# Involution summed by DMA, and ScalarE ordered by TensorE's milestones

### Which function is being tuned?

```python
# layer 0, on the group-normalised image xn
y = w1 @ xn + b1                               # 256 -> 64 channels
y = depthwise_conv3x3(y, wd) + bd
w = (w2 @ y + b2).reshape(B, 16, 3, 3, H, W)   # nine weights per pixel and group
for kh in range(3):
    for kw in range(3):                        # the involution
        out += xp[:, :, :, kh:kh + H, kw:kw + W] * w[:, :, kh, kw][:, :, None]
x = x + out
# layer 1: x = x + linear_attention(groupnorm(x)), with softplus on q and k
```

### What does the change do?

GpSimd takes over the middle product, from a copy of its weights that ScalarE makes in SBUF (`w_mid`). VectorE writes the three upper products straight into one of three total buffers (`sums`), in two instructions, and starts with the side products. GpSimd adds one side product onto the total for odd pairs and two for even ones, and the three lower products are added by an accumulating DMA from SBUF to SBUF that GpSimd issues, 128 partitions x 2 rows x 3 KB. TensorE gathers the total (12 matmuls) and, directly, the middle product (4) and for odd pairs one side product (4); before it was 20 for each pair. For the first pair of a block the bias of the weights is copied into PSUM by ScalarE in place of a bias matmul. ScalarE's steps are put in another order. For the last but one pair GpSimd adds the lower products itself and VectorE takes the statistics from PSUM; the last pair is gathered directly in another order.

The removed lines of the rewritten functions are left out here, as those functions are printed above.

```diff
...
+SUM_BUFS = 3
+END_BANKS = (2, 3)
...
+sums = [prod[:, 2:BR, 0:KW, :], place[:, :].rearrange("p (s k c) -> p s k c", s=2, k=KW), prod[:, 0:2, 0:KW, :]]
...
     def involution():
+        def multiply_middle(q):
+            pool.wait_ge(mid_copied, q + 1)
+            pool.wait_ge(xt_evac, q + 1)
+            if q >= 2:
+                pool.wait_ge(last_used, q - 1)
+            here, r = q % 4 * 2, q % 2 * 2
+            nc.gpsimd.tensor_tensor(halves_first(prod[:, r:r + 2, 2 * KW - 1, :]),
+                                    w_mid[:, q % 2, :, :, :].unsqueeze(4).to_broadcast([P, 2, 2, GROUPS, GC // 2]),
+                                    halves_first(ring[:, here:here + 2, :]), ALU.mult).then_inc(mid_done, 1)
+        def add_products(q):
+            r, total = q % 2 * 2, sums[q % SUM_BUFS]
+            pool.wait_ge(mult_side, q + 1)
+            ins = nc.gpsimd.tensor_tensor(total[:, :, 0, :], total[:, :, 0, :], prod[:, r:r + 2, KW, :], ALU.add)
+            if q % 2 == 0:
+                pool.wait_ge(mult_above, q + 1)
+                ins = nc.gpsimd.tensor_tensor(total[:, :, 1, :], total[:, :, 1, :], prod[:, r:r + 2, KW + 1, :], ALU.add)
+            ins.then_inc(add_done, 1)
+            pool.wait_ge(mult_done, q + 1)
+            pool.wait_ge(add_done, q + 1)
+            nc.gpsimd.dma_start(total.rearrange("p r k c -> p r (k c)"), prod[:, r:r + 2, 2 * KW:TAPS, :].rearrange("p r k c -> p r (k c)"),
+                                accum_op=ALU.add).then_inc(sum_landed[q % SUM_BUFS], 16)
+        for q in range(PAIRS - 2):
+            multiply_middle(q)
+            add_products(q)
+        multiply_middle(PAIRS - 2)
+        pool.wait_ge(mult_done, PAIRS - 1)
+        total = sums[(PAIRS - 2) % SUM_BUFS]
+        nc.gpsimd.tensor_tensor(total, total, prod[:, 0:2, 2 * KW:TAPS, :], ALU.add).then_inc(end_added, 1)
+        multiply_middle(PAIRS - 1)
...
+    def middle_out(q):
+        act.wait_ge(w_ready, q + 1)
+        if q >= 2:
+            act.wait_ge(mid_done, q - 1)
+        nc.scalar.copy(w_mid[:, q % 2, :, :, :], middle_weights(q % 2)).then_inc(mid_copied, 1)
+    def keep_bias():
+        act.wait_ge(bias_mm, 1)
+        nc.scalar.copy(b2_all[:, :, :], tap_weights(1)[:, :, 0, :]).then_inc(bias_kept, 1)
+    def set_bias(s):
+        act.wait_ge(bias_kept, 1)
+        act.wait_ge(mult_done, 2 * s - 1)
+        act.wait_ge(mid_copied, 2 * s - 1)
+        nc.scalar.copy(tap_weights(0), b2_all[:, :, :].unsqueeze(2).to_broadcast([P, TAP_ROWS, 2, KW_W])).then_inc(bias_set, 1)
...
         def step(s, par):
+            if s == 0:
+                middle_out(0)
+                keep_bias()
+            if s > 0:
+                middle_out(2 * s)
+                if ahead(s, 2):
+                    normalise(s + 2, par)
+            if s > 1:
+                add_mean(s - 2, 1)
+            if s >= 0:
+                middle_out(2 * s + 1)
             if ahead(s, 1):
                 y_high_out(s + 1)
+            if s > 1:
+                sum_x1(s - 2, 1)
+            if ahead(s, 1) and s >= 0:
+                y_low_out(s + 1)
+                xt_out(s + 1, 1 - par, 0)
             if s == -1:
                 xt_out(0, 0, 0)
                 xt_out(0, 0, 1)
...
                 normalise(2, 0)
                 return
             if ahead(s, 1):
+                set_bias(s + 1)
             if s > 0:
+                add_mean(s - 1, 0)
+            if s > 1:
+                sum_x1(s - 2, 0)
             if ahead(s, 1):
                 y2_out(s + 1, 1 - par)
                 xt_out(s + 1, 1 - par, 1)
             if s == NB - 1:
                 clear_edge()
+                add_mean(s - 1, 1)
         block_steps(step)
+        for h in (1, 0):
+            sum_x1(NB - 2, h)
+        add_mean(NB - 1, 0)
...
         def products(s, par, pair):
+            q, r = 2 * s + pair, 2 * pair
+            total = sums[q % SUM_BUFS]
+            dve.wait_ge(mid_copied, q + 1)
             here = BR * par + r
             def ring_rows(start):
                 return row_pair(ring, start, (start + 1) % RING)
+            def multiply(into, taps, h, start, first=0):
                 return nc.vector.tensor_tensor(
+                    into.rearrange("p r k (g c) -> p r k g c", c=GC),
+                    tap_weights(pair)[:, h, :, first * GROUPS:(first + taps) * GROUPS].rearrange("p r (k g) -> p r k g", g=GROUPS).unsqueeze(4).to_broadcast([P, 2, taps, GROUPS, GC]),
                     ring_rows(start).unsqueeze(2).to_broadcast([P, 2, taps, CH]).rearrange("p r k (g c) -> p r k g c", c=GC),
                     ALU.mult)
+            def sides():
+                if q >= 2:
+                    dve.wait_ge(add_done, q - 1)
+                    if pair == 1:
+                        dve.wait_ge(last_used, q - 1)
+                return multiply(prod[:, r:r + 2, KW:2 * KW - 1, :], KW - 1, 2, here)
+            def wait_total():
+                if q >= SUM_BUFS:
+                    dve.wait_ge(inv_ready, 2 * (q - 2))
+                if q == 1:
+                    dve.wait_ge(wq_stored, 16)
+            def below():
+                if q >= 2:
+                    dve.wait_ge(sum_landed[(q - 2) % SUM_BUFS], 16 * ((q - 2) // SUM_BUFS + 1))
+                if q == PAIRS - 1:
+                    dve.wait_ge(edge_clear, 1)
+                else:
+                    dve.wait_ge(xt_evac, q + 2)
+                return multiply(prod[:, r:r + 2, 2 * KW:TAPS, :], KW, 1, here + 1)
+            above = (here - 1) % RING
+            if q == 0:
                 dve.wait_ge(xt_evac, 1)
+            if q == PAIRS - 1:
+                wait_total()
+                multiply(total, KW, 0, above).then_inc(end_first, 1)
+                sides().then_inc(end_side, 1)
+                below().then_inc(mult_done, 1)
+                return
+            if q == PAIRS - 2:
+                sides().then_inc(end_side, 1)
+                wait_total()
+                multiply(total, KW, 0, above).then_inc(end_first, 1)
+                below().then_inc(mult_done, 1)
+                return
+            sides()
+            wait_total()
+            multiply(total[:, :, 0:1, :], 1, 0, above).then_inc(mult_side, 1)
+            multiply(total[:, :, 1:KW, :], 2, 0, above, first=1).then_inc(mult_above, 1)
+            below().then_inc(mult_done, 1)
...
+        def last_stats(pair):
+            for h in range(HALVES):
+                ins = nc.vector.bn_stats(end_stats[:, h, 2 * pair:2 * pair + 2, :].rearrange("p n s -> p (n s)"),
+                                         ps[:, END_BANKS[pair], h * 2 * COLS:(h + 1) * 2 * COLS])
+            return ins
+        dve.wait_ge(end_gathered, 1)
+        last_stats(0).then_inc(end_counted, 1)
...
+                pe.wait_ge(mid_copied, 2 * s + pair - 1)
             if s == 0 and pair == 0:
                 pe.wait_ge(std_ready, 1)
             both = tap_weights(pair)
             taps = both.rearrange("p h r (w g) -> p h r w g", w=KW)
+            seeded = (s > 0) == (pair == 0)
+            if pair == 1 or s == 0:
+                ins = mm(both, inside_bf[:, :], b2_parts[:, :].rearrange("p (h n) -> p h n", h=TAP_ROWS).unsqueeze(2).to_broadcast([BIAS_ROWS, TAP_ROWS, 2, KW_W]),
+                         start=True, stop=(s == 0 and pair == 1))
+                if s == 0 and pair == 1:
+                    ins.then_inc(bias_mm, 1)
+                    pe.wait_ge(bias_kept, 1)
+            else:
+                pe.wait_ge(bias_set, s)
             at = 0
             for (kw, n), size in zip(W2_PARTS, W2_SIZES):
                 into = taps[:, 0:n, :, KERNEL_COLS.index(kw), :]
                 columns = w2_s[:, at:at + size].rearrange("p (h r g) -> p h r g", r=2, h=n)
                 at += size
+                ins = mm(into, y2[:, par, pair, KW - 1 - kw:KW - 1 - kw + COLS], columns, start=False, stop=(seeded or n == TAP_ROWS), skip_group_check=seeded)
             ins.then_inc(w_ready, 1)
+        def turn_rows(bank, source, taps, start=False, stop=False):
+            order = [(r, h, k) for r in range(2) for h in range(HALVES) for k in taps]
+            for r, h, k in order:
+                o = h * 256 + r * P
+                ins = mm(ps[:, bank, o:o + P], source[:, r, k - taps[0], h * P:(h + 1) * P], turns[:, KERNEL_COLS[k % KW], :],
+                         start=(start and (r, h, k) == order[0]), stop=(stop and (r, h, k) == order[-1]), is_transpose=True)
             return ins
+        def gather_middle(q, bank, taps=(2 * KW - 1,)):
+            pe.wait_ge(mid_done, q + 1)
+            r = q % 2 * 2
+            return turn_rows(bank, prod[:, r:r + 2, taps[0]:2 * KW, :], taps, start=(q < PAIRS - 1))
+        def gather_direct(q):
+            if q >= 2:
+                pe.wait_ge(x1_done, q - 1)
+            if q % 2 == 1:
+                pe.wait_ge(mult_side, q + 1)
+            gather_middle(q, INV_BANK + q % 2, (KW + 1, KW + 2)[1 - q % 2:]).then_inc(last_used, 1)
```

(125 more changed lines are left out.)

75 lines of the change are left out of this document (16 added, 59 removed).

### Where does the old version spend its time?

How to read it: one execution, slowest core, us unless ns; L and a number is a source line. 1 busy time by engine, 2 the same in 40 slices (tenths; PEclk the granted TensorE clock), 3 DMA queues, 4 the chain that set the end, 5 groups by cost and what they waited for, 6 DMA issues and landing times.

```text
span 784.2 us, 15109 instructions; the slowest of 8 cores (780.6 to 784.2 us)
## 1 busy us (share of the span) xinstructions
PE 697.4 (89%) x5622; PEld 575.5 (73%) x5622; DVE 667.4 (85%) x940; ACT 545.9 (70%) x1126; POOL 465.5 (59%) x272
## 2 busy tenths in 40 slices
PE   1005899999999999999986999999999999999997
PEld 0002698999999999999874777777777677777775
DVE  5777899999999999999989999999997455555555
ACT  0001477777777777777755887788778899999995
POOL 0500599999999999999963444334432445445443
PEclk9556999999999999999999999999999999999999
DMA  8991000000000000000007787778778356555653
GB/s 238 323 324 52 1 3 1 1 2 1 2 2 1 2 1 1 2 2 2 1 7 155 176 182 182 189 180 179 182 188 189 126 200 212 198 194 200 215 189 135
DMA packets 109679, 86.96 MB, mean 111 GB/s; under 512 B 70692, under 2 KB 87976, under 8 KB 109608
## 3 DMA queue, kind: packets, MB, share of 16 engines
q1 hardware_dynamic: 109608, 86.01, 39.4%
HBM read 35.39 MB, written 33.82 MB: 88 GB/s over the span
## 4 chain that ended last, share of the span: by engine, by line
PE 63%; DVE 22%; SPq 6%; issue 4%; DMA 2%; ACT 1%; POOL 1%; DVEq 1%; ACTq 0%; POOLq 0%
PE ps L1336 17%; PE ps L1473 11%; PE ps L1304 8%; PE ps L1522 7%; DVE arena L1046 6%; SPq L370 5%; DVE arena L1067 5%; PE ps L1330 5%; DVE ps L1074 5%; PE ps L1251 4%; PE ps L1534 3%; PE ps L1289 3%; DVE arena L1058 3%; DMA X<-x_in 2%; DVE arena L956 2%
## 5 line engine op out<-in xcount | busy, mean ns | idle before, releaser
L956 DVE TENSOR_TENSOR arena<-ps,arena 128x1536 f32<-128x1536 f32 (+1 forms) x192 | 291.8, 1571 | 4.3 <-PE ps L1330 3.9
L462 POOL TENSOR_TENSOR arena<-arena 128x512 f16<-128x512 f32 x64 | 74.4, 1162 | 117.0 <-DVE arena L1058 117.0
L449 POOL TENSOR_TENSOR place<-arena 128x1536 f32<-128x1536 f32 x32 | 110.8, 3464 | 55.0 <-DVE arena L956 55.0
L472 POOL TENSOR_TENSOR arena<-arena 128x512 f32<-128x512 f32 x64 | 81.2, 1270 | 98.6 <-ACT arena L713 98.6
L1336 PE MATMUL ps<-consts,arena 128*128 128x128 f32 x912 | 115.8, 275 | 1.5 <-DVE arena L956 1.0
L1336 PEld LDWEIGHTS ps<-consts,arena 128*128 128x128 f32 x912 | 100.8, 140 | 14.6 <-ACT X L585 10.8
L449 POOL TENSOR_TENSOR arena<-arena 128x1536 f32<-128x1536 f32 x31 | 107.7, 3475 | 5.7 <-DVE arena L956 5.5
L1452 PE MATMUL ps<-arena 128*128 128x258 f16 x768 | 96.0, 274 | 6.9 <-DVE arena L1080 1.2
L1441 PE MATMUL ps<-wk_parts,arena 128*128 128x256 f16 x756 | 92.8, 272 | 2.9 <-POOL arena L462 2.9
L1452 PEld LDWEIGHTS ps<-arena 128*128 128x128 f16 x768 | 69.0, 96 | 33.7 <-DVE arena L1080 23.0
L1473 PE MATMUL ps<-arena,place 128*128 128x512 f16 x384 | 88.4, 379 | 0.0
(11 more groups left out here) (175 smaller groups left out, 1377.7 us busy)
## 6 DMA issues: line engine op xcount, KB each, us to landing
x_store<-arena SPq DMA_DIRECT2D x64, 256.0 KB, 2.5
arena<-x_store SPq DMA_DIRECT2D x64, 256.0 KB, 3.1
out_dram<-X SPq DMA_DIRECT2D x31, 512.0 KB, 3.0
X<-x_in SPq DMA_DIRECT2D x13, 1024.0 KB, 25.3
X<-x_in SPq DMA_DIRECT2D x6, 512.0 KB, 16.9
arena<-arena SPq DMA_TRANSPOSE x64, 3.1
consts<-consts_in SPq DMA_DIRECT2D x1, 616.0 KB
out_dram<-X SPq DMA_DIRECT2D x2, 256.0 KB, 2.1
```

The lines of the kernel that those rows point to most:

```text
L449: nc.gpsimd.tensor_tensor(total, prod[:, rows, 0:KW, :], prod[:, rows, 2 * KW:TAPS, :], ALU.add).then_inc(sum_two, 1)
L462: nc.gpsimd.tensor_tensor(x_parts[:, u % X_SLOTS, 1, :, :, :].rearrange("p t h m -> p (t h m)"), xs[:, u % 2, :, :, :].rearrange("p t h m ...
L472: nc.gpsimd.tensor_tensor(q_sb[:, par, h, :], q_sb[:, par, h, :], q_act[:, par, h, :], ALU.add).then_inc(q_ready, 1)
L956: return nc.vector.tensor_tensor(prod[:, r:r + 2, tap:tap + taps, :].rearrange("p r k (g c) -> p r k g c", c=GC), tap_weights(pair)[:, h, ...
```

### What were the times without the change?

| | |
|---|---|
| time, median of 3 runs | 785.33 us (783.5 to 785.45) |
| the profiled execution | 786.14 us, span 784.2 us |
| TensorE matmuls busy | 697.4 us, 89% of the span |
| VectorE busy | 667.4 us, 85% |
| ScalarE busy | 545.9 us, 70% |
| GpSimd busy | 465.5 us, 59% |

### Faster or slower?

Change in run time: -1.6%.

| | before | after |
|---|---|---|
| time, median | 784.41 us (783.47 to 785.45, 4 runs) | 771.94 us (770.32 to 772.75, 4 runs) |
| ratio | | 0.9838, 95% interval 0.9814 to 0.9862 |
| span of the profiled execution | 784.2 us | 770.9 us |

The account below looks back on a forecast made before the run. The prediction took the row loop to be bound by TensorE, with VectorE right behind it. From 785.3 us it subtracted 18.5 for TensorE's matmuls over 31 blocks and added 1.5 for stalls, giving 768 us, range 762 to 785.

Parts of the forecast that it names:

- four transposes and one bias matmul per block: Row loop, TensorE: transposing matmuls fall from 40 to 36, one of two bias matmuls goes; 31 blocks shorten by 18.5 us.
- the forecast's sum: Whole kernel: 785.3 - 18.5 + 1.5 for stalls, 768 us.
- VectorE's loss of the middle product: Row loop: VectorE loses 0.68 us a pair, pays one more instruction, stays just behind TensorE, about 4.5 us against 4.7.
- GpSimd's loss of the long addition: Row loop: GpSimd keeps, per pair, a middle product and one or two short additions, 3.2 us.
- the 1.5 us a pair that the forecast had left for the issue of the DMA: Row loop, GpSimd: its 3.2 us of work per pair leaves 1.5 us for issuing the DMA.
- The term of 0.60 us per block: Row loop, TensorE: a block gets shorter by 4 x 0.109 + 0.16 = 0.60 us.
- ScalarE's copies: Row loop: a small copy per pair and one larger copy per block, expected to fit into ScalarE's idle time.
- the term of 1.5 us for stalls: Row loop: some of the saving may be lost in stalls as the DMA nears the period; 1.5 us added.
- three total buffers: Row loop, accumulating DMA: three buffers give each sum more than a pair's time to land.
- The accumulating DMA itself: Row loop: 786 KB per pair, both operands counted at 323 GB/s, takes 4.9 us, near the period.

### Why was the prediction right, and where it was off?

The main cause: before the change two engines were full in the row loop, and the change took work from both. Per block of two pairs TensorE needed 10.16 us and VectorE 10.12 us. After the change TensorE needs 9.61 us, and VectorE, whose four instructions start 1.13, 0.60, 1.13 and 1.66 us apart, some 9.05 us. From the first to the last of the 32 blocks, 31 x 0.55 us = 17.0 us come free, of which late DMAs and a longer end take some 4.5 us back. Measured were 12.5 us.

- The forecast read the gain off TensorE's matmuls, four transposes and one bias matmul per block, as the work on the path. Taken out of the kernel before by themselves they gave 786.63 us against 787.96 us (0.9981, 0.9972 to 0.9991), about 1.5 us in place of 18.5: the chain of waits had named TensorE alone, but VectorE stood 0.04 us per block behind it. Put back into the kernel after, they took the whole gain away (1.0000, 0.9987 to 1.0012). So the matmuls are necessary and, alone, worth almost nothing; the forecast's sum holds because VectorE is relieved in the same change, as it assumed.
- VectorE's loss of the middle product, which the forecast took as 0.68 us per pair from the record (0.60 by the starts) with one more instruction to pay for, was said to keep VectorE just behind TensorE, at about 4.5 us a pair against 4.7. The starts give 4.52 against 4.80, and after the change VectorE does have idle time. The middle product taken out alone gave nothing that can be measured (0.9992, 0.9982 to 1.0001). Both taken out together gave 0.9846 (0.9832 to 0.9861), nearly the 0.9838 (0.9814 to 0.9862) of the change.
- GpSimd's loss of the long addition was counted as room for its new work, not as a gain. With TensorE and VectorE relieved in the kernel before, cutting that addition to a third, which left GpSimd half idle, changed nothing in the block's 9.73 us: TensorE's order holds that period by itself. But without the cut GpSimd's additions started 9.72 us apart for two pairs, with no recorded wait between them, so GpSimd was the third full engine there, 0.01 us behind. Its old work would not fit into a block of 9.61 us, and less so with two middle products of 1.04 us, from one start to the next. This is read from these starts; a kernel with the long additions and the change's other parts was not run. Nor did the change leave GpSimd much room: where it waits for no other engine, its instructions for two pairs take 9.43 us of the 9.61, and the 1.5 us a pair that the forecast had left for the issue of the DMA are used up.
- The order counts as well. With TensorE's five matmuls and VectorE's middle product left out of the kernel before, the block stopped at 9.73 us and not at 9.56, because the four transposes among them had stood between two steps of the first 1x1 convolution and covered ScalarE's copy there; 0.17 us of wait per block appeared. The change puts twelve transposes between these two steps (four of the image, eight of products), and that wait, which came in nearly every block, is not in its trace.
- The term of 0.60 us per block was 0.55 us. Behind the transposes the six weight matmuls take 0.73 us where the six behind a bias matmul take 0.67: the first of them starts 0.05 us late, for ScalarE's copy of the depthwise result, since less work of TensorE lies between now. Over 31 blocks that is 1.5 us. ScalarE's copies otherwise fit into its idle time, as the forecast had it: its busy time rose from 36.7 to 41.1 us in 50.
- The step that failed in size is the term of 1.5 us for stalls. With half the bytes in the accumulating DMA the kernel came to 0.9791 (0.9777 to 0.9805) of its time before, so the DMA and its issue cost 3.7 us, give or take 2.2. The forecast relied on three total buffers, which give each sum more than a pair's time to land, and TensorE's matmuls, which read the totals, waited for one only at the end of the row loop (on the slowest core once more). The waits came at another place: VectorE waited for a landing 7 to 15 times, by core, each time ahead of the three lower products. These have two buffers, from which the DMA reads, and VectorE may overwrite one only when the DMA of the pair before last has landed. Part of the lateness is GpSimd's own, since 23 to 27 of the 62 issues waited last for its own addition.
- The end of the row loop was not in the sum. From the last depthwise convolution to the end of the kernel it took 390.9 to 391.0 us before and 392.1 to 394.2 us after. TensorE's timeline there in the kernel after (start, duration, idle before):

```profile
383.77 0.83 PE L1446 MATMUL ps<-consts,y 128*128 128x96 f32 x6
386.49 5.02 PE L1455 MATMUL ps<-consts,arena 128*128 128x128 f32 x44 [1.89 <-DMA arena<-arena]
391.35 1.47 PE L1455 MATMUL ps<-consts,place 128*128 128x128 f32 x12
392.66 4.09 PE L1455 MATMUL ps<-consts,arena 128*128 128x128 f32 x36
```

  TensorE waits 1.89 us for a sum to land and then turns 44 + 12 + 36 = 92 tiles in one go; before it was 76 behind the last weights, since the sum of the fourth pair from the end was gathered earlier and the last but one pair took 20 in place of 24. The wait is part of the 3.7 us; with half the bytes the end still took 391.5 to 391.9 us, so 0.8 us are the longer end itself.

The sum by these terms: 18.5 - 1.5 of smaller savings per block - 3.7 for the DMA - 0.8 at the end = 12.5 us, as measured. That it closes to the tenth is chance, since the 3.7 us are known to 2.2 us only. The forecast had 1.5 us for the DMA and nothing for the smaller saving and the end.

The accumulating DMA itself came out near its estimate. The forecast took 4.9 us for a pair's 786 KB; in the stretch from 200 to 250 us the DMA engines were busy for 0.91 of the time:

```profile
200.00:250.00 50.00, 49.83 (x433) 44.23 (x432) 47.38 (x43) 41.12 (x116) 43.03 (x38) 1.00 0.91 162
```

With 9.61 / 2 = 4.8 us per pair that is 4.4 us of DMA time a pair. From issue to landing the accumulating DMAs took 6.7 us, and 3.9 us at half the size. The Trainium skill, page "DMA: Bandwidth & Descriptors", section "Anatomy of one DMA — SWDGE (gpsimd) path", fits a DMA of GpSimd's queue as 2.0 us plus the bytes over 436 GB/s, an estimate of 3.8 us here and 2.9 us at half the size. Both measured times are longer, and the measurement decides. The Trainium skill, page "Collectives: The Full Stack", section "The bandwidth ceiling: the fold count and why AG ≠ RS ≠ AR", says that the add of a ReduceScatter, done in the DMA path, needs two source reads for each chunk. The 4.4 us fit that, as they lie nearer to the 4.9 us that counted both operands than to half of it; no run counts the reads.

What stays open: the new order of ScalarE and the other treatment of the last but one pair were not run by themselves, so their share in these terms is not known. Nor is the share of GpSimd's issue in the 3.7 us told apart from that of the landing: with half the bytes GpSimd's next instruction also started 0.61 us after an issue in place of 0.78.

### What carries over to other kernels?

Where two engines show no idle time, the chain of waits names only the slower one. Measure the distance from one start to the next of each full engine over one period, before and after its relief; the new period is at least the longest that is left. A piece that relieves one of two full engines shows nothing by itself, so such pieces have to be judged together. An engine without a recorded wait is shown to be the bound when its work is cut and the period falls; when the period stays, another bound of the same length is shown, and not that the engine had room. Work moved to a DMA should be sized by the time to landing and by the buffers that it reads, as well as by the bandwidth: at 0.91 busy, late landings and issues cost some 3.7 us of the 17.0 us that had come free.

### What did the hardware show?

A GpSimd record can grow while the next GpSimd instruction starts no later. GpSimd's timeline in the kernel after (start, duration, idle before):

```profile
238.94 1.54 POOL L460 TENSOR_TENSOR arena<-w_mid,arena 128x512 f32<-128x512 f32 x1
239.98 1.73 POOL L470 TENSOR_TENSOR arena<-arena 128x512 f32<-128x512 f32 x1
241.23 1.72 POOL L473 TENSOR_TENSOR arena<-arena 128x512 f32<-128x512 f32 x1
243.50 1.20 POOL L479 DMA_DIRECT2D arena<-arena  x1 [0.56 <-POOL arena L473]
244.28 1.54 POOL L460 TENSOR_TENSOR arena<-w_mid,arena 128x512 f32<-128x512 f32 x1
245.32 1.72 POOL L470 TENSOR_TENSOR arena<-arena 128x512 f32<-128x512 f32 x1
247.60 1.20 POOL L479 DMA_DIRECT2D arena<-arena  x1 [0.56 <-POOL arena L470]
248.37 1.54 POOL L460 TENSOR_TENSOR arena<-w_mid,arena 128x512 f32<-128x512 f32 x1
```

The short addition, with records of 1.28 us in the kernel before, has records of 1.72 us here, but the next addition starts 241.23 - 239.98 = 1.25 us later, as it did in the kernel before with TensorE and VectorE relieved (1.23 us). The records overlap, and for GpSimd's next instruction the distance of the starts is what counts. The same holds for the issue of the DMA, 1.20 us in its record and 244.28 - 243.50 = 0.78 us to the next start. What waits for an addition's end does see the longer record: the issue of the DMA starts 243.50 - 241.23 = 2.27 us after the addition that it waits for, the 1.72 us of the record and 0.56 us of wait. So two pairs take GpSimd 248.37 - 238.94 = 9.43 us here.
